# Row means taken along by the output projections, and centred rows made in one instruction, in a two-layer perceiver block

## The chip, the cores and the metric

The kernel runs on one core of a Trainium2 chip. The metric is the device time of one execution in microseconds. A core has a matrix engine (TensorE, PE in the rows, with its weight loads as PEld), a vector engine (VectorE, DVE), a scalar engine for activations (ScalarE, ACT), GpSimd (POOL), and SyncE (SP), which here only issues DMA transfers. They run their own instruction streams in order and wait for each other on semaphores.

## The reference, cut to what matters

A residual stream `x` of 2 x 32 tokens with 512 features passes six blocks, each of which reads a layer norm of it. The change touches the last three of them and what lies between:

```python
x = x + _L1_xattn_ref(_layernorm(x), ctx_4096, mask, Wq, Wk, Wv, Wo, q_norm_w, k_norm_w)
x = x + _L1_attn_ref(_layernorm(x), Wq, bq, Wk, bk, Wv, bv, Wo, bo)
x = x + _L1_ffn_ref(_layernorm(x), W, b, A, B, gate_w, gate_b)

def _layernorm(x, axis=-1, eps=1e-05):
    m = jnp.mean(x, axis=axis, keepdims=True)
    v = jnp.var(x, axis=axis, keepdims=True)
    return (x - m) / jnp.sqrt(v + eps)
```

The first is cross-attention: 32 query heads of 128 features in 8 groups, 512 context positions for each of the 2 batches, and an output projection `out @ Wo.T` from 4096 to 512 features. The second is an attention among the 32 heads of each token, with an output projection from 512 to 512. The third is a linear layer `x @ W.T + b` plus a low-rank term whose rank (8, 16, 32 or 64) a small softmax gate picks for each token.

## The kernel before

In this part of the kernel the 64 tokens stand twice on the 128 partitions: partitions 0 to 63 hold features 0 to 255 of each token and partitions 64 to 127 hold features 256 to 511 (`x2`, a view of `xw`, 128x256). All matmuls here are float32, and the trace records each of them as two.

**Cross-attention.** One loop over 16 units (8 groups of heads x 2 batches). For each unit PE makes scores (L591), DVE adds the mask and finds the row's minimum (L932), ACT takes the exponential (L1171), DVE divides by the sum (L939, L940), PE transposes the probabilities (L601), ACT copies them out of PSUM (L1180), PE multiplies them by the values (L610) and DVE copies the result into `otx` (L924). PE runs three units deep, so that the engines work on different units at a time. The output projection, `out_heads(g)` (L579), takes one weight item of 1 MB per group of heads and accumulates in PSUM bank 7. It is called for two groups at a time: after units 5, 9 and 13, and for the last two groups behind the loop. The items come through a ring of five slots; the last three wait until a slot is free.

**The norm between two blocks** is `add_both` and `centre` on DVE (L739 and L729 to L734): add the projection from PSUM to `x2`, take statistics of each half, copy each half's statistics to the other half, combine them, add the epsilon for the variance, and subtract the mean into `xn2`. The division by the standard deviation is not done there: POOL raises the variance to the power -0.5 (L1248), and the first instruction that reads a projection of `xn2` multiplies by it. `turn_x2` on PE (L364) transposes `xn2`, ACT copies that to `xT` (L1184), and the projections of the next block follow (`project`, L371; L670 for the low-rank factor and the gate).

**Between them PE multiplies a constant tile**: `warm(name, bank)` (L348) issues a number of bf16 128x512 matmuls whose result nobody reads. The table `WARM` gives the number for each place: 11 at `norm4` and 11 at `norm5`, which stand between the end of an output projection and the transposes of the next centred rows, 3 behind each pair of transposes, 2 at `rank`.

**After the second centre** the path runs over the gate: matmul L670, DVE L999 and L1000, ACT L1206, DVE L1005 to L1011 (the masked low-rank activations `xm`), a PE transpose (L677), a DVE copy (L1016), two PE matmuls (L680), and the last DVE instruction (L1018), whose result is stored.

**Loads.** When the projection of keys and values is done (semaphore `kv_unit_done`), SP issues the five last weight matrices (`l1w`, 1 MB each), the block `late` with biases and low-rank factors, and then, each when its ring slot is free, the last three items.

Of the kernel before, what the change touches and what calls it, by code (L numbers as in the profile page):

```python
# [19 lines left out]
ALU = mybir.AluOpType  # L20
ACT = mybir.ActivationFunctionType
# [26 lines left out]

L_AG, L_BT, L_ROWS, L_QKB, L_N = 0, 272, 784, 1296, 2064

SLOT = 2048
SLOTS = 5
(I_WK, I_WQ, I_WV, I_WO, I_W1A, I_W2A, I_SH, I_W1B, I_W2B, I_W3, I_SW3, I_XQ, I_XO) = (
# [8 lines left out]

WARM = [("first", 60), ("norm4", 11), ("turn4", 3), ("soft2", 9), ("pv2", 1), ("lo", 3), ("move", 2), ("norm5", 11), ("turn5", 3), ("rank", 2)]
UNITS, TILES = 32, 8
# [12 lines left out]
raw_in8 raw_in9 raw_in10 raw_in11 raw_in12 raw_in13 raw_in14 raw_in15 raw_in16 raw_in17 mask_in  # L77
x_up late_in l1w_in0 l1w_in1 l1w_in2 l1w_in3 l1w_in4 out_done
slot0 slot1 slot2 slot3 slot4 item_used high_done low_done
# [14 lines left out]

def build(nc, x_d, cst_d, fb_d, rw_d, ctx_d, kv_d, items_d, mask_d, late_d, l1w_d, out_d):
    with ExitStack() as ctx:
# [46 lines left out]
        DVE_SPLIT_AFTER = {6: (12, 13), 14: (14, 15), 18: (16,), 21: (17,)}  # L143
        l1w = [lastw[:, i, :].rearrange("p (k n) -> p k n", k=KC) for i in range(5)]
        otx = lastw[:, 5, :].rearrange("p (h t) -> p h t", t=T)
        late = lastw[:, 6:8, :].rearrange("p a n -> p (a n)")[:, 0:L_N]

# [31 lines left out]
        lp, at = r2[:, 2048:2560], r2[:, 2560:3072]  # L179
        of = lastw[:, 5, 0:256].rearrange("p (i t) -> p i t", i=4)  # L180

        xm, xmT = lastw[0:T, 5, 256:320], lastw[0:T, 5, 320:384]

# [64 lines left out]
        @block.sync  # L248
        def _(sp):
            def load_item(i):  # L250
                if i >= SLOTS:
                    sp.wait_ge(s["item_used"], i - SLOTS + 1)
                if i == SLOTS - 1:
                    sp.wait_ge(s["mix_done"], 1)
                sp.dma_start(slot(i), items_d[i]).then_inc(s[f"slot{i % SLOTS}"], 16)

            def load_raw(i):
                key, lo, n = PIECES[i]
                if key == ("w", 2):
                    wait_low(sp, 11)  # L260
                if key == ("w", 3):
                    sp.wait_ge(s["q2_ready"], B)
                sp.dma_start(raw[key][:, lo:lo + n], kv_d[key[1] + 2 * (key[0] == "w")][:, lo:lo + n])\  # L263
                  .then_inc(s[f"raw_in{i}"], 16)

            for i in range(8):
                load_raw(i)
            sp.dma_start(x[:, :], x_d).then_inc(s["x_in"], 16)
            sp.dma_start(cst[:, :], cst_d).then_inc(s["cst_in"], 16)
            for b in range(B):  # L270
                sp.dma_start(ctxn[:, 4 * b:4 * b + 4, :], ctx_d[:, 4 * b:4 * b + 4, :]).then_inc(s[f"ctx_in{b}"], 16)
                if b == 0:
                    for i in range(8, 12):
                        load_raw(i)
            load_raw(12)
            load_raw(13)
            load_item(0)
            for i in range(1, 4):
                load_item(i)
            sp.dma_start(rw_t[:, :], rw_d).then_inc(s["rw_in"], 16)  # L280
            for i in range(4, 9):
                load_item(i)
                if i == 6:
                    load_raw(14)
                    load_raw(15)
                if i == 7:

                    sp.wait_ge(s["item_used"], I_WO + 1)
                    sp.dma_start(fb[:, :], fb_d).then_inc(s["fb_in"], 16)
            load_raw(16)  # L290
            load_raw(17)
            for i in range(9, ITEMS - 8 + SLOTS):
                load_item(i)
            sp.wait_ge(s["kT_psum"], KUNITS)
            for g in range(4):
                sp.dma_start(nmask[S * g:S * g + S, :], mask_d).then_inc(s["mask_in"], 16)
            sp.wait_ge(s["kv_unit_done"], UNITS)
            for i in range(5):
                sp.dma_start(lastw[:, i, :], l1w_d[i]).then_inc(s[f"l1w_in{i}"], 16)
            sp.dma_start(late, late_d).then_inc(s["late_in"], 16)  # L300
            for i in range(ITEMS - 8 + SLOTS, ITEMS):
                load_item(i)
            sp.wait_ge(s["fin_ready"], 1)
            sp.dma_start(out_d[:, 0:256], xw[0:T, 0:256]).then_inc(s["out_done"], 16)
            sp.wait_ge(s["out_done"], 32)
# [3 lines left out]
        def _(pe):  # L309
# [262 lines left out]
            def out_heads(g):  # L572
                i = I_XO + g
                item(i)
                pe.wait_ge(s["otx_ready"], 2 * g + 2)
                w = slot(i).rearrange("p (j n) -> p j n", j=GH)
                for j in range(GH):
                    for h in range(2):
                        mm = pe.matmul(halves(7)[h], otx[:, GH * g + j, :], w[:, j, 256 * h:256 * h + 256],  # L579
                                       start=(g == 0 and j == 0), stop=(g == KVH - 1 and j == GH - 1),  # L580
                                       skip_group_check=True)
                mm.then_inc(s["item_used"], 1)

            for k in range(NU + 3):
# [28 lines left out]
                if u in (5, 9, 13):  # L613
                    for g in (u // 2 - 2, u // 2 - 1):
                        out_heads(g)
            for g in (KVH - 2, KVH - 1):
                out_heads(g)

# [5 lines left out]
            for n, i, done in ((0, 0, "lq_done"), (1, 1, "lk_done"), (2, 2, "lv_done")):  # L624
                pe.wait_ge(s[f"l1w_in{i}"], 16)
                project(n, xT, l1w[i]).then_inc(s[done], 1)

# [33 lines left out]
            pe.wait_ge(s["of_ready"], 1)  # L661
            project(4, of, l1w[3]).then_inc(s["ly_done"], 1)


            warm("norm5", 0)
            turn_x2(5)
            warm("turn5", 0)
            pe.wait_ge(s["xT_ready"], 5)
            for kc in range(KC):
                mm = pe.matmul(ps[0:T, 4, 0:68], xT[:, kc, :], late[:, L_AG + 68 * kc:L_AG + 68 * kc + 68],  # L670
                               start=(kc == 0), stop=(kc == KC - 1))
            mm.then_inc(s["xa_done"], 1)
            pe.wait_ge(s["l1w_in4"], 16)
            project(3, xT, l1w[4], stop=False)
            warm("rank", 0)
            pe.wait_ge(s["xm_ready"], 1)
# [8 lines left out]
        def _(dve):  # L685
# [40 lines left out]

            def centre(n):

                link(dve.bn_stats(st_own, x2))  # L729
                dve.tensor_copy(st_other[0:T, :], st_own[T:P, :])  # L730
                link(dve.tensor_copy(st_other[T:P, :], st_own[0:T, :]))
                link(dve.bn_aggr(mv2, st12))
                dve.tensor_scalar(ve2, mv2[:, 1:2], LN_EPS, None, ALU.add).then_inc(s["var_ready"], 1)  # L733
                dve.tensor_scalar(xn2, x2, mv2[:, 0:1], None, ALU.subtract).then_inc(s["xn_ready"], 1)  # L734
                dve.wait_ge(s["rstd_ready"], n + 1)
# [207 lines left out]
            for u in range(NU - 2, NU):  # L943
                out_copy(u)
            dve.wait_ge(s["x_up"], 1)
            dve.wait_ge(s["item_used"], ITEMS)
            add_both(7)


            centre(4)  # L950
            dve.wait_ge(s["late_in"], 16)
# [30 lines left out]
            for f in range(2):  # L982
# [5 lines left out]
                   .then_inc(s["lo_ready"], 1)  # L988
            link(dve.tensor_tensor(x2, x2, rows[:, 0:256], ALU.add))
            dve.wait_ge(s["ly_done"], 1)  # L990
            add_both(4)


            centre(5)
            before = sc[0:T, 72:80]
            dve.memset(before[:, 0:1], 0.0)
            link(dve.tensor_tensor(x2, x2, rows[:, 256:512], ALU.add))
            dve.wait_ge(s["xa_done"], 1)
            link(dve.scalar_tensor_tensor(gsc, ps[0:T, 4, 64:68], rstd, cst[0:T, C_GB:C_GB + 4], ALU.mult, ALU.add))  # L999
            dve.tensor_reduce(rz[0:T, 0:1], gsc, AX_X, ALU.max, negate=True).then_inc(s["ge_in"], 1)  # L1000
# [10 lines left out]
            dve.scalar_tensor_tensor(xm.rearrange("p (i j) -> p i j", j=8),  # L1011
                                     ps[0:T, 4, 0:64].rearrange("p (i j) -> p i j", j=8), inv,
                                     f.unsqueeze(2).to_broadcast([T, 8, 8]), ALU.mult, ALU.mult)\
# [8 lines left out]
        def _(act):  # L1022
# [143 lines left out]

            NU = KVH * B
            for u in range(NU + 2):
                if u < NU:
                    act.wait_ge(s["pmax_ready"], u + 1)  # L1170
                    act.activation(pb[u % 3], pb[u % 3], ACT.Exp, bias=pmx[:, u:u + 1], scale=-1.0,  # L1171
                                   accum_out=psm[:, u:u + 1]).then_inc(s["pexp_done"], 1)
# [169 lines left out]
```

## Time and profile before

| | |
|---|---|
| median of 3 runs | 246.63 us (246.36 to 246.81) |
| the profiled execution, its own time | 246.12 us |
| its span, first to last instruction | 243.9 us |
| PE busy | 234.3 us, 96% of the span |
| DVE busy | 110.0 us, 45% |
| ACT busy | 107.3 us, 44% |
| POOL busy | 30.0 us, 12% |
| granted TensorE clock, mean | 0.998 |
| HBM read | 52.44 MB |

The span is what the trace covers; 2.2 us of the execution's own time lie outside it. Busy shares are means over the whole span. A matmul of the constant tile counts as busy PE like any other, so PE's 96% does not say that its work is all needed. What a change of one stage is worth is read from that stage: which of the waits there ends last.

### The profile page before, as it was taken

Reading aid. Unit: us, or ns where it says so; the run is one execution under the profiler, and the core shown is the slowest. Engines: PE = TensorE matmul, PEld = TensorE weight load, DVE = VectorE, ACT = ScalarE, POOL = GpSimd, SP = SyncE. Lnnn points to the kernel's source line nnn. Section 1 sums busy time; section 2 is a strip of 40 time slices with the busy share of each in tenths; the row PEclk is TensorE's granted clock in tenths of the full one; section 3 lists DMA queues with packets and bytes.
Section 4 is the critical chain, followed back from the end, with each engine's and each line's share of the span. In section 5 each row is a group of like instructions: output and inputs, shape, how many; then the busy total and the mean of one; then the engine's idle time right before and its main releaser. Section 6 shows DMA issues by size and latency. Waiting matters only on the chain.

```text
span 243.9 us, 4459 instructions
## 1 busy us (share of the span) xinstructions
PE 234.3 (96%) x1759; PEld 158.0 (65%) x1764; DVE 110.0 (45%) x320; ACT 107.3 (44%) x293; POOL 30.0 (12%) x49
## 2 busy tenths in 40 slices
PE   7989989999999999999999999999999999999894
PEld 7568757678454566533788888875776776756451
DVE  2689654635473532433314420016644444027642
ACT  5578313736544230732698852225643424002100
POOL 1000000242201030333134320000000000010000
PEclk9999999999999999999999999999999999999999
DMA  6999948909799999889950001009969150000000
GB/s 207 326 404 420 417 189 301 382 9 379 227 383 360 424 426 420 367 309 424 429 226 0 0 4 43 3 0 336 427 273 300 46 175 0 3 0 1 5 3 22
DMA packets 9525, 52.86 MB, mean 217 GB/s; under 512 B 1248, under 2 KB 1504, under 8 KB 4000
## 3 DMA queue, kind: packets, MB, share of 16 engines
q1 hardware_dynamic: 9424, 52.51, 55.7%
q8 instruction: 14, 0.23, 0.4%
q10 hardware_dynamic: 80, 0.07, 0.1%
q14 instruction: 7, 0.06, 0.1%
HBM read 52.44 MB, written 0.13 MB: 215 GB/s over the span
## 4 chain that ended last, share of the span: by engine, by line
PE 85%; DVE 7%; DMA 3%; SPq 1%; issue 1%; ACT 1%; POOL 0%; ACTq 0%; POOLq 0%
PE ps L333 29%; PE ps L610 6%; PE ps L579 6%; PE ps L470 6%; PE ps L558 6%; PE ps L591 5%; PE ps L371 5%; PE ps L348 4%; PE ps L520 3%; PE ps L342 3%; PE ps L601 3%; DMA kT<-in_kv 3%; SPq L263 1%; DVE wsp L712 1%; PE ps L548 1%
## 5 line engine op out<-in xcount | busy, mean ns | idle before, releaser
L333 PE MATMUL ps<-wsp,cts 128*128 128x512 f32 x384 | 97.2, 401 | 1.5 <-DVE wsp L712 1.3
L333 PEld LDWEIGHTS ps<-wsp,cts 128*128 128x128 f32 x384 | 69.6, 188 | 19.6 <-issue 2.5
L932 DVE CUSTOM_DVE_ANT_0 r<-ps,kn 128x512 f32<-128x512 f32 x16 | 11.1, 691 | 29.2 <-PE ps L591 29.2
L1171 ACT ACTIVATE r<-r,sc 128x512 f32<-128x512 f32 x16 | 11.6, 724 | 21.5 <-DVE sc L932 21.5
L702 DVE TENSOR_SCALAR kn<-kn,sc 128x128 f32<-128x128 f32 x64 | 13.9, 280 | 14.6 <-POOL sc L1222 14.6
L1048 ACT ACTIVATE ksq<-kn 128x128 f32<-128x128 f32 x64 | 19.0, 298 | 0.5
L1053 ACT ACTIVATE V<-ps 128x512 f32<-128x512 f32 x16 | 9.5, 595 | 19.6 <-PE ps L333 19.5
L610 PE MATMUL ps<-r,V 128*128 128x128 f32 x128 | 17.0, 277 | 0.1
L1222 POOL TENSOR_TENSOR sc<-sc 128x4 f32<-128x4 f32 x16 | 16.6, 1039 | 1.3
L591 PE MATMUL ps<-kT,r 128*128 128x512 f32 x32 | 16.5, 602 | 0.0
L610 PEld LDWEIGHTS ps<-r,V 128*128 128x128 f32 x128 | 15.5, 192 | 0.5 <-ACT r L1180 0.5
L470 PE MATMUL ps<-ring,xT 128*64 128x512 f32 x64 | 14.8, 598 | 0.0
L579 PE MATMUL ps<-ring,lastw 128*64 128x256 f32 x128 | 14.7, 382 | 0.0
L558 PE MATMUL ps<-ring,xT 128*64 128x512 f32 x64 | 14.4, 597 | 0.0
L1040 ACT ACTIVATE kn<-ps 128x512 f32<-128x512 f32 x16 | 9.5, 595 | 10.5 <-PE ps L333 10.5
L601 PEld LDWEIGHTS ps<-cst,r 128*128 128x128 f32 x64 | 7.8, 141 | 8.8 <-issue 4.6
L1031 ACT ACTIVATE kT<-ps 128x512 f32<-128x512 f32 x16 | 9.4, 589 | 7.0 <-PE ps L342 7.0
L1218 POOL TENSOR_SCALAR sc<-sc 128x4 f32<-128x4 f32 x16 | 4.6, 288 | 64.0 <-ACT ksq L1048 63.1
L1248 POOL TENSOR_TENSOR sc<-sc 128x1 f32<-128x1 f32 x2 | 1.2, 578 | 90.8 <-DVE sc L733 90.8
L1048 ACT ACTIVATION_READ_ACCUMULATOR ksq<-kn 128x1 f32 x64 | 12.0, 187 | 0.0
L579 PEld LDWEIGHTS ps<-ring,lastw 128*64 128x64 f32 x128 | 8.8, 137 | 4.5
L1180 ACT ACTIVATE r<-ps 128x512 f32<-128x512 f32 x16 | 9.3, 579 | 4.8 <-PE ps L601 4.8
(209 smaller groups left out, 279.9 us busy)
## 6 DMA issues: line engine op xcount, KB each, us to landing
ring<-in_items SPq DMA_DIRECT2D x34, 1024.0 KB, 8.9
lastw<-in_l1w SPq DMA_DIRECT2D x5, 1024.0 KB, 9.0
kT<-in_kv SPq DMA_DIRECT2D x12, 256.0 KB, 5.9
V<-in_ctx SPq DMA_DIRECT2D x2, 1024.0 KB, 9.7
kT<-in_kv SPq DMA_DIRECT2D x4, 512.0 KB, 10.0
r<-in_fb SPq DMA_DIRECT2D x1, 1408.0 KB, 5.7
lastw<-in_late SPq DMA_DIRECT2D x1, 1032.0 KB, 14.8
V<-in_kv SPq DMA_DIRECT2D x2, 512.0 KB, 9.8
```

Source lines behind the costliest of these rows:

```text
L333: mm = pe.matmul(bank(u % 2), a, w, start=(kc == 0 and q == 0), stop=(kc == KC - 1 and q == 2))
L371: mm = pe.matmul(halves(n)[h], lhs[:, kc, :], w[:, kc, 256 * h:256 * h + 256], start=(start and kc == 0), stop=(stop and kc == KC - 1), sk ...
L470: mm = pe.matmul(ps[T * h:T * h + T, n, :], xT[:, 2 * a + k, :], w[:, k, h, :], start=(a == 0 and k == 0), stop=(a == 1 and k == 1))
L558: mm = pe.matmul(ps[T * h:T * h + T, (3, 4, 6, 7)[m], :], xT[:, 2 * a + k, :], w[:, k, h, :], start=(a == 0 and k == 0), stop=(a == 1 and ...
L579: mm = pe.matmul(halves(7)[h], otx[:, GH * g + j, :], w[:, j, 256 * h:256 * h + 256], start=(g == 0 and j == 0), stop=(g == KVH - 1 and j ...
L591: pe.matmul(bank(SBANKS[k % 3]), qTx[:, g, b, :], kT[:, g, b, :], start=True, stop=True).then_inc(s["sx_done"], 1)
L601: mm = pe.transpose(ps[:, (2, 5)[u % 2], P * j:P * j + P], pb[u % 3][:, P * j:P * j + P], ident)
L610: mm = pe.matmul(ps[:, 3 + u % 2, 0:P], V[:, g // 4, 4 * b + j, HD * (g % 4):HD * (g % 4) + HD], ptb[u % 2][:, P * j:P * j + P], start=(j ...
L702: ins = dve.tensor_scalar(cols, cols, rk[v % 2][:, g:g + 1], None, ALU.mult)
L1048: ins = act.activation(ksq[:, head], kn[:, k % 3, head], ACT.Square, scale=float(HD ** -0.5), accum_out=kms[k % 2][:, g:g + 1])
L1171: act.activation(pb[u % 3], pb[u % 3], ACT.Exp, bias=pmx[:, u:u + 1], scale=-1.0, accum_out=psm[:, u:u + 1]).then_inc(s["pexp_done"], 1)
L1222: pool.tensor_tensor(rk[k % 2], kms[k % 2], nhalf, ALU.pow).then_inc(s["rk_ready"], 1)
```

## The change

The mean of a projection's output row is itself a projection: with the mean of each weight row as an additional output column, the matmul gives the sum and its mean together. The change uses that in two places.

- The weight items of the last two groups of cross-attention and of the last attention output get a layout of 257 columns for 256. ACT computes the extra column (`row_mean`): four copies of 128x512 into a scratch area with an accumulated sum, then one small strided copy. It does so inside the attention loop, ahead of units 9 and 13 and ahead of the last copy of probabilities.
- Those two items no longer pass through the ring; they and the attention output weights are loaded in runs of 1 KB for 8 KB, as the first loads behind `kv_unit_done`. The last linear layer's weights take over the place of one of them, so that their load is issued only when the cross-attention's last output matmul is done. The low-rank and gate factors get a load and a place of their own.
- The matmuls of the last two groups accumulate in bank 1 by themselves. The six groups before them are added to `x2` and centred while PE still works on the last two (`add_both(7)`, `centre_rest`). Behind PE one DVE instruction makes the centred rows: (PSUM - its mean column) + what was centred before (`centre_with`). The statistics for the variance are taken from the centred rows after that, and the addition to `x2` comes last; PE's second projection waits for it (`x_summed`), as it writes the same bank.
- `norm4` and `norm5` go from 11 matmuls of the constant tile to 5.

```diff
-WARM = [("first", 60), ("norm4", 11), ("turn4", 3), ("soft2", 9), ("pv2", 1), ("lo", 3), ("move", 2), ("norm5", 11), ("turn5", 3), ("rank", 2)]
+WARM = [("first", 60), ("norm4", 5), ("turn4", 3), ("soft2", 9), ("pv2", 1), ("lo", 3), ("move", 2), ("norm5", 5), ("turn5", 3), ("rank", 2)]
...
             sp.wait_ge(s["kv_unit_done"], UNITS)
-            for i in range(5):
+            for i in range(2):
+                sp.dma_start(last_w[i][:, :, 0:256], items_d[ITEMS - 2 + i].rearrange("p (a n) -> p a n", n=256))\
+                  .then_inc(s[f"last_in{i}"], 16)
+            for i in range(3):
                 sp.dma_start(lastw[:, i, :], l1w_d[i]).then_inc(s[f"l1w_in{i}"], 16)
             sp.dma_start(late, late_d).then_inc(s["late_in"], 16)
-            for i in range(ITEMS - 8 + SLOTS, ITEMS):
+            sp.dma_start(ag_sb, ag_d).then_inc(s["ag_in"], 16)
+            sp.dma_start(wo1[:, :, 0:256], l1w_d[3].rearrange("p (a n) -> p a n", n=256)).then_inc(s["l1w_in3"], 16)
+            for i in range(ITEMS - 8 + SLOTS, ITEMS - 2):
                 load_item(i)
+            sp.wait_ge(s["item_used"], ITEMS)
+            sp.dma_start(lw[:, o4:o4 + SLOT], l1w_d[4]).then_inc(s["l1w_in4"], 16)
...
+            def out_last(i):
+
+                g = KVH - 2 + i
+                pe.wait_ge(s[f"last_in{i}"], 16)
+                pe.wait_ge(s["row_means"], i + 1)
+                pe.wait_ge(s["otx_ready"], 2 * g + 2)
+                for j in range(GH):
+                    for h in range(2):
+                        mm = pe.matmul(halves(1, 0, HALF)[h], otx[:, GH * g + j, :], last_w[i][:, 2 * j + h, :],
+                                       start=(i == 0 and j == 0), stop=(i == 1 and j == GH - 1), skip_group_check=True)
                 mm.then_inc(s["item_used"], 1)
...
             for n, i, done in ((0, 0, "lq_done"), (1, 1, "lk_done"), (2, 2, "lv_done")):
                 pe.wait_ge(s[f"l1w_in{i}"], 16)
+                if n == 1:
+                    pe.wait_ge(s["x_summed"], 1)
                 project(n, xT, l1w[i]).then_inc(s[done], 1)
...
-            def centre(n):
-                link(dve.bn_stats(st_own, x2))
+            def row_stats(src):
+                link(dve.bn_stats(st_own, src))
                 dve.tensor_copy(st_other[0:T, :], st_own[T:P, :])
                 link(dve.tensor_copy(st_other[T:P, :], st_own[0:T, :]))
                 link(dve.bn_aggr(mv2, st12))
+
+            def centre_rest():
+
+                row_stats(x2)
+                link(dve.tensor_scalar(xn2, x2, mv2[:, 0:1], None, ALU.subtract))
+
+            def centre_with(n, k):
+
+                dve.scalar_tensor_tensor(xn2, ps[:, k, 0:256], ps[:, k, 256:257], xn2, ALU.subtract, ALU.add)\
+                   .then_inc(s["xn_ready"], 1)
+                dve.wait_ge(s["xn_ready"], n)
+                row_stats(xn2)
                 dve.tensor_scalar(ve2, mv2[:, 1:2], LN_EPS, None, ALU.add).then_inc(s["var_ready"], 1)
-                dve.tensor_scalar(xn2, x2, mv2[:, 0:1], None, ALU.subtract).then_inc(s["xn_ready"], 1)
+                dve.tensor_tensor(x2, ps[:, k, 0:256], x2, ALU.add).then_inc(s["x_summed"], 1)
                 dve.wait_ge(s["rstd_ready"], n + 1)
...
             dve.wait_ge(s["x_up"], 1)
+            dve.wait_ge(s["item_used"], ITEMS - 2)
+            add_both(7)
+            centre_rest()
             dve.wait_ge(s["item_used"], ITEMS)
-            add_both(7)
-            centre(4)
+            centre_with(4, 1)
...
             link(dve.tensor_tensor(x2, x2, rows[:, 0:256], ALU.add))
+            centre_rest()
             dve.wait_ge(s["ly_done"], 1)
-            add_both(4)
-            centre(5)
+            centre_with(5, 4)
+            dve.wait_ge(s["x_summed"], 2)
...
+            def row_mean(src):
+
+                for j in range(4):
+                    act.activation(junk[j], src[:, 2 * j:2 * j + 2, 0:256], ACT.Copy, scale=1.0 / D,
+                                   accum_out=src[:, 2 * j, 256:257]).then_inc(s["mean_step"], 1)
+                means[0] += 4
+                act.wait_ge(s["mean_step"], means[0])
+                pair = src.rearrange("p (j h) n -> p h j n", h=2)
+                act.activation(pair[:, 1, :, 256], pair[:, 0, :, 256], ACT.Copy).then_inc(s["row_means"], 1)
+
+            means = [0]
             for u in range(NU + 2):
+                if u in (9, 13):
+                    act.wait_ge(s[f"last_in{u // 4 - 2}"], 16)
+                    row_mean(last_w[u // 4 - 2])
+                if u == NU + 1:
+                    act.wait_ge(s["l1w_in3"], 16)
+                    row_mean(wo1)
```

Left out: the new layout of the weight area, the projection of the last attention output written out with 257 columns (`wo1`, bank 4), and the low-rank and gate matmul L670, which moves from bank 4 to bank 0 and reads `ag_sb`.

## Rows read from the trace of the kernel before

**Rows 1.** The page: chain that ended last, shares of the span by engine.
```profile
PE 85%; DVE 7%; DMA 3%; SPq 1%; issue 1%; ACT 1%; POOL 0%; ACTq 0%; POOLq 0%
```

**Rows 2.** The same chain in order of time, 203 to 244 us: start, duration, what.
```profile
211.47 3.60 PE ps L579 x32
...
215.24 2.32 PE ps L348 x10
...
231.41 1.95 PE ps L371 x16
...
233.52 2.32 PE ps L348 x10
...
239.05 0.54 PE ps L348 x2
```

**Rows 3.** Timeline, first centre: start, duration, engine, line, [idle before <- releaser].
```profile
215.19 0.42 DVE L739 TENSOR_TENSOR xw<-ps,xw 128x256 f32<-128x256 f32 x1 [3.39 <-PE ps L579]
...
215.65 0.43 DVE L729 BATCH_NORM_STATS2 sc<-xw 128x6 f32<-128x256 f32 x1
...
216.74 0.15 DVE L733 TENSOR_SCALAR sc<-sc 128x1 f32<-128x1 f32 x1
216.81 0.34 DVE L734 TENSOR_SCALAR xnw<-xw,sc 128x256 f32<-128x256 f32 x1
216.97 0.60 POOL L1248 TENSOR_TENSOR sc<-sc 128x1 f32<-128x1 f32 x1 [73.42 <-DVE sc L733]
217.21 0.33 PEld L364 LDWEIGHTS ps<-cst,xnw 128*128 128x128 f32 x2
...
220.45 0.48 DVE L956 SCALAR_TENSOR_TENSOR r<-ps,sc,lastw 128x256 f32<-128x256 f32 x1 [3.30 <-PE ps L371]
```

**Rows 4.** Timeline, second centre and what follows it.
```profile
233.48 0.42 DVE L739 TENSOR_TENSOR xw<-ps,xw 128x256 f32<-128x256 f32 x1 [2.94 <-PE ps L371]
...
235.32 0.56 POOL L1248 TENSOR_TENSOR sc<-sc 128x1 f32<-128x1 f32 x1 [17.42 <-DVE sc L733]
...
235.92 0.42 DVE L997 TENSOR_TENSOR xw<-xw,lastw 128x256 f32<-128x256 f32 x1 [0.48 <-issue]
...
237.45 0.21 DVE L999 SCALAR_TENSOR_TENSOR sc<-ps,sc,cst 64x4 f32<-64x4 f32 x1 [1.10 <-PE ps L670]
...
239.04 0.28 DVE L1011 SCALAR_TENSOR_TENSOR lastw<-ps,sc 64x64 f32<-64x64 f32 x1
239.52 0.11 PEld L677 LDWEIGHTS ps<-cst,lastw 64*64 64x64 f32 x1 [0.42 <-DVE lastw L1011]
```

**Rows 5.** Timeline, SP's load issues and ACT around L579 (180.48 and 205.36 us).
```profile
164.28 2.50 SPq L299 DMA_DIRECT2D lastw<-in_l1w  x5
...
180.71 0.58 ACT L1180 ACTIVATE r<-ps 128x512 f32<-128x512 f32 x1
185.98 0.72 ACT L1171 ACTIVATE r<-r,sc 128x512 f32<-128x512 f32 x1 [4.69 <-DVE sc L932]
...
209.66 0.60 ACT L1180 ACTIVATE r<-ps 128x512 f32<-128x512 f32 x1 [4.83 <-PE ps L601]
```

**Rows 6.** Groups of ACT instructions by line and shape: busy us, mean ns of one.
```profile
L1064 ACT ACTIVATE cts<-kT 128x512 fp32r<-128x512 f32 x8 | 4.7, 624 | 2.8 <-DMA kT<-in_kv 2.8
...
L1206 ACT ACTIVATE sc<-sc 64x4 f32<-64x4 f32 x1 | 0.3, 297 | 1.4 <-DVE sc L1000 1.4
```

**Rows 7.** DMA: packets of 2 to 8 us; issues of 182 to 200 us, median us to landing.
```profile
DMA packets 934, 1.72 MB, mean 286 GB/s; under 512 B 95, under 2 KB 95, under 8 KB 934
...
ring<-in_items SPq DMA_DIRECT2D x3, 1024.0 KB, 5.2
```

**Rows 8.** Stretches: length, busy us of each engine, granted clock, DMA share, GB/s.
```profile
164.00:180.50 16.50, 16.06 (x96) 11.03 (x94) 10.74 (x37) 9.71 (x22) 0.00 (x0) 1.00 0.93 375
...
224.00:230.00 6.00, 5.07 (x265) 3.70 (x269) 4.85 (x14) 1.56 (x5) 0.00 (x0) 1.00 0.02 5
```

**Rows 9.** Groups of PE instructions by line and shape, 180 to 244 us.
```profile
L646 PE MATMUL ps<-kn,r 32*32 32x17 f32 x128 | 1.7, 187 | 0.4 <-issue 0.3
```

More of the change, by code:

```diff
@@ L47 @@
 FB_EB, FB_SB, FB_SB3, FB_N = 0, 2048, 2304, 2816
-L_AG, L_BT, L_ROWS, L_QKB, L_N = 0, 272, 784, 1296, 2064
+L_BT, L_ROWS, L_QKB, L_N = 0, 512, 1024, 1792
 SLOT = 2048
+HALF = 257
+WIDE = 8 * HALF
 SLOTS = 5
@@ L77 @@
 raw_in8 raw_in9 raw_in10 raw_in11 raw_in12 raw_in13 raw_in14 raw_in15 raw_in16 raw_in17 mask_in
-x_up late_in l1w_in0 l1w_in1 l1w_in2 l1w_in3 l1w_in4 out_done
+x_up late_in ag_in last_in0 last_in1 row_means mean_step x_summed l1w_in0 l1w_in1 l1w_in2 l1w_in3 l1w_in4 out_done
 slot0 slot1 slot2 slot3 slot4 item_used high_done low_done
@@ L92, with build @@
 """.split()
-def build(nc, x_d, cst_d, fb_d, rw_d, ctx_d, kv_d, items_d, mask_d, late_d, l1w_d, out_d):
+def build(nc, x_d, cst_d, fb_d, rw_d, ctx_d, kv_d, items_d, mask_d, late_d, ag_d, l1w_d, out_d):
     with ExitStack() as ctx:
@@ L143, in build @@
         DVE_SPLIT_AFTER = {6: (12, 13), 14: (14, 15), 18: (16,), 21: (17,)}
-        l1w = [lastw[:, i, :].rearrange("p (k n) -> p k n", k=KC) for i in range(5)]
-        otx = lastw[:, 5, :].rearrange("p (h t) -> p h t", t=T)
-        late = lastw[:, 6:8, :].rearrange("p a n -> p (a n)")[:, 0:L_N]
+        lw = lastw.rearrange("p a n -> p (a n)")
+        l1w = [lastw[:, i, :].rearrange("p (k n) -> p k n", k=KC) for i in range(3)]
+        o3, o4 = 3 * SLOT, 3 * SLOT + WIDE
+        wo1 = lw[:, o3:o3 + WIDE].rearrange("p (a n) -> p a n", n=HALF)
+        w_ffn = lw[:, o4:o4 + SLOT].rearrange("p (k n) -> p k n", k=KC)
+        o5 = o4 + WIDE
+        otx = lw[:, o5:o5 + SLOT].rearrange("p (h t) -> p h t", t=T)
+        late = lw[:, o5 + SLOT:o5 + SLOT + L_N]
+        o7 = o5 + SLOT + L_N
+        last_w = [lw[:, o:o + WIDE].rearrange("p (a n) -> p a n", n=HALF) for o in (o7, o4)]
+        ag_sb = r1[:, 2048:2320]
+        junk = [v.rearrange("p (h n) -> p h n", h=2) for v in (r2[:, 2560:3072], ksq[:, :], kn[:, 0, :], kn[:, 1, :])]
         prob, probT = r1[:, 0:512], r1[:, 512:1024]
@@ L179, in build @@
         lp, at = r2[:, 2048:2560], r2[:, 2560:3072]
-        of = lastw[:, 5, 0:256].rearrange("p (i t) -> p i t", i=4)
-        xm, xmT = lastw[0:T, 5, 256:320], lastw[0:T, 5, 320:384]
+        of = lw[:, o5:o5 + 256].rearrange("p (i t) -> p i t", i=4)
+        xm, xmT = lw[0:T, o5 + 256:o5 + 320], lw[0:T, o5 + 320:o5 + 384]
         SBANKS = (6, 0, 1)
@@ L579, in out_heads @@
                         mm = pe.matmul(halves(7)[h], otx[:, GH * g + j, :], w[:, j, 256 * h:256 * h + 256],
-                                       start=(g == 0 and j == 0), stop=(g == KVH - 1 and j == GH - 1),
+                                       start=(g == 0 and j == 0), stop=(g == KVH - 3 and j == GH - 1),
                                        skip_group_check=True)
+                mm.then_inc(s["item_used"], 1)
+            def out_last(i):
[7 more added lines that the diff above has]
+                                       start=(i == 0 and j == 0), stop=(i == 1 and j == GH - 1), skip_group_check=True)
                 mm.then_inc(s["item_used"], 1)
@@ L615, in _ @@
                         out_heads(g)
-            for g in (KVH - 2, KVH - 1):
-                out_heads(g)
+            for i in range(2):
+                out_last(i)
             warm("norm4", 6)
@@ L661, in _ @@
             pe.wait_ge(s["of_ready"], 1)
-            project(4, of, l1w[3]).then_inc(s["ly_done"], 1)
-            warm("norm5", 0)
+            pe.wait_ge(s["row_means"], 3)
+            for kc in range(KC):
+                for h in range(2):
+                    mm = pe.matmul(halves(4, 0, HALF)[h], of[:, kc, :], wo1[:, 2 * kc + h, :], start=(kc == 0),
+                                   stop=(kc == KC - 1), skip_group_check=True)
+            mm.then_inc(s["ly_done"], 1)
+            warm("norm5", 7)
             turn_x2(5)
-            warm("turn5", 0)
+            warm("turn5", 7)
             pe.wait_ge(s["xT_ready"], 5)
+            pe.wait_ge(s["ag_in"], 16)
             for kc in range(KC):
-                mm = pe.matmul(ps[0:T, 4, 0:68], xT[:, kc, :], late[:, L_AG + 68 * kc:L_AG + 68 * kc + 68],
+                mm = pe.matmul(ps[0:T, 0, 0:68], xT[:, kc, :], ag_sb[:, 68 * kc:68 * kc + 68],
                                start=(kc == 0), stop=(kc == KC - 1))
@@ L673, in _ @@
             pe.wait_ge(s["l1w_in4"], 16)
-            project(3, xT, l1w[4], stop=False)
-            warm("rank", 0)
+            project(3, xT, w_ffn, stop=False)
+            warm("rank", 7)
             pe.wait_ge(s["xm_ready"], 1)
@@ L998, in _ @@
             dve.wait_ge(s["xa_done"], 1)
-            link(dve.scalar_tensor_tensor(gsc, ps[0:T, 4, 64:68], rstd, cst[0:T, C_GB:C_GB + 4], ALU.mult, ALU.add))
+            link(dve.scalar_tensor_tensor(gsc, ps[0:T, 0, 64:68], rstd, cst[0:T, C_GB:C_GB + 4], ALU.mult, ALU.add))
             dve.tensor_reduce(rz[0:T, 0:1], gsc, AX_X, ALU.max, negate=True).then_inc(s["ge_in"], 1)
@@ L1011, in _ @@
             dve.scalar_tensor_tensor(xm.rearrange("p (i j) -> p i j", j=8),
-                                     ps[0:T, 4, 0:64].rearrange("p (i j) -> p i j", j=8), inv,
+                                     ps[0:T, 0, 0:64].rearrange("p (i j) -> p i j", j=8), inv,
                                      f.unsqueeze(2).to_broadcast([T, 8, 8]), ALU.mult, ALU.mult)\
@@ L1328 @@
     two = lambda v: np.repeat(v.reshape(2, 256), T, axis=0)
-    late_d = np.concatenate([ag, bt, two(i["L1_attn_bo"]), two(i["L1_ffn_b"]), qkb], axis=1)
+    late_d = np.concatenate([bt, two(i["L1_attn_bo"]), two(i["L1_ffn_b"]), qkb], axis=1)
     nc = _bacc.Bacc("TRN2", target_bir_lowering=False, num_devices=1)
@@ L1333 @@
     for name, a in (("x", x_d), ("cst", cst_d), ("fb", fb_d), ("rw", rw_d), ("ctx", ctx_d), ("kv", kv_d),
-                    ("items", items_d), ("mask", mask_d), ("late", late_d), ("l1w", l1w_d)):
+                    ("items", items_d), ("mask", mask_d), ("late", late_d), ("ag", ag), ("l1w", l1w_d)):
         a = np.ascontiguousarray(a)
```

## The prediction

> **What bounds the kernel now.** I read the page first. The chain of waits that ended last is 85% PE [rows 1], and a share says nothing of a stage, so the next view is that chain in order of time over the last 40 us [rows 2]. The reader should see that PE's last output matmuls of cross-attention (L579) end at 211.47 + 3.60 = 215.07, and that 2.32 us of L348 follow at once: matmuls of the constant tile, no work. The same stands behind the last attention output projection (L371, ends 233.36). The chain counts these as PE work, but they are what PE does while DVE makes the centred rows. Third view, the timeline of the first centre [rows 3]: DVE starts its sum at 215.19 and ends the centred rows at 216.81 + 0.34 = 217.15; PE loads the first transpose's operand 0.06 later, at 217.21, and the warm matmuls end at 215.24 + 2.32 = 217.56. So two things end nearly together: the rows come about 0.2 us before PE is through with its eleven matmuls. Shortening one alone would give little: without the cut in `WARM` DVE's shorter way would be worth nothing, and without DVE's shorter way the cut would be worth 0.2. The change does both, at both centres. The second centre has the same picture [rows 4], with a difference behind it: DVE waits only 1.10 us for PE at L999.
>
> **The change, part by part.** *The first centre.* Behind PE's last output matmul there now stands one DVE instruction. The nearest row is L956, a three-operand instruction of 128x256 out of PSUM: 0.48 [rows 3]. It starts at 215.19, ends at 215.67, and PE may go on at 215.73. PE's own side: five warm matmuls for eleven. The chain holds ten records for eleven in the code; eleven in 2.32 us are 0.211 each, so six fewer are 1.27 us, and they end at 217.56 - 1.27 = 216.29. PE is therefore the later one, with about 0.4 us over DVE, and the transposes come 1.27 us earlier. The matmuls have 257 columns for 256: 3.60/256 = 0.014 us. First term: 1.27 - 0.01 = **1.25 us**.
>
> What moved behind the centred rows has to be ready in time. From the sum to the variance's start on POOL it took 216.97 - 215.19 = 1.78 us; with 0.48 in place of 0.42 for the first instruction it is 1.84, so POOL ends at 215.19 + 1.84 + 0.60 = 217.63. The first reader is L956, which now could start at 220.45 - 1.25 = 219.20 [rows 3]: 1.6 us to spare. The addition to `x2` starts where L734 started, about 0.07 later (216.88), and takes 0.42: 217.30. PE's second projection waits for that; the first ends no earlier than about 219. Both are hidden by PE's first projection; without it they would cost up to 1.6 us.
>
> *The second centre.* The output matmuls grow by 1.95/256 = 0.01 [rows 2], PE again saves 1.27, and its side of L999 falls to 237.45 - 1.26 = 236.19. DVE's side does not fall: L739 to POOL took 235.32 - 233.48 = 1.84, now 1.91 with the longer first instruction, so POOL ends at 233.48 + 1.91 + 0.56 = 235.95, L997 follows 0.04 later and takes 0.42, and L999 can start at 236.44 [rows 4]. It is now DVE that is last, by 0.25, and L999 gains 237.45 - 236.44 = 1.01 us. From there to the end of L1011 nothing changes: 239.04 + 0.28 - 1.01 = 238.31. Before, the operand of L677 was loaded 0.20 behind L1011's end, while two warm matmuls filled PE from 239.05 to 239.59 [rows 2, 4]; I read that as PE being last by 0.14 against the 0.06 of the first centre. PE's side is now 239.52 - 1.26 = 238.26, DVE's 238.31 + 0.06 = 238.37: gain 1.15. If the 0.20 is latency, it is 1.01. I take **1.10 us**; with the DVE instruction at 0.42 it would be 0.06 more.
>
> *Work moved ahead of PE's end.* The first sum with `centre_rest` takes what L739 to L734 took, 217.15 - 215.19 = 1.96 less the 0.07 of L733. It fits into DVE's wait of 3.39 us before L739, and at the second centre 1.5 us (without the sum) fit into 2.94 [rows 3, 4]. Without that cover they would cost 1.9 and 1.5.
>
> *Row means on ACT, three times.* The trace has no copy of 128x512 with a sum out of SBUF. Below, the plain copy L1064 at 0.62; above, the exponential L1171 with its sum at 0.72 [rows 5, 6]. Four of them are 2.5 to 2.9; the strided copy of 128x4 I take at L1206's 0.30, and 0.1 for the wait between: 2.9 to 3.3, I take 3.0. Where it stands ACT has nothing to do: PE runs 32 records of L579, and ACT waits 4.69 us after the copy at 180.71 (so again ahead of unit 13) and 4.83 before 209.66 [rows 5]. Queued behind are the exponential of the unit and with it the whole loop; 1.4 us remain. Price: nothing. Without the cover it would be 9.
>
> *Loads in runs of 1 KB.* No row shows such runs. Above: a packet of 1 KB takes as long as one of the 934 in the 6 us from 2 to 8, whose mean is 1.84 KB; 1024 packets then take 6.6 us [rows 7]. Below: nothing lost, 2.8 us for 1.05 MB at 375 GB/s [rows 8]. Even at 6.6 the first two land by 164.3 + 2 + 13.2 = 179.5, where ACT first needs one after 181.3, and the third, behind three whole matrices and the biases, by about 164.3 + 2 + 3 x 6.6 + 11 = 197, where ACT wants it at 204.8 and PE the item behind it after 205.4 [rows 5]. The last linear layer's weights now wait for the last L579, so about 214.9 on, 5.2 us to landing [rows 7]: 220 against a need near 236. Nothing else is queued on SP but the store. The low-rank and gate factors are 0.14 MB among these loads, and L670 keeps its shape in its other bank. Price: nothing.
>
> **Sum.** 1.25 + 1.10 = 2.35. The span goes from 243.9 to 241.55, the profiled execution from 246.12 to 243.77. That execution is 0.51 below the median of 246.63, so the median becomes 246.63 - 2.35 = **244.28**; I say 244.3.
>
> **The clock.** PE is kept at the full clock in this stage: it was granted 1.00 from 224 to 230, where PE was busy 5.07 of 6.00 us [rows 8]. The change takes twelve warm matmuls out, but the time that they filled goes too, and what remains is not thinner than that stretch. If the clock fell to 1.2 GHz at the second centre, PE's stream from 233.52 to 239.59 [rows 2], 6.07 us less the 1.27 taken out, would take twice as long: 244.3 + 4.8 = 249.1. The rule that speaks against the change stands in the Trainium skill, "TensorE: Matmul & The Clock Gate", Part 1: the lower clock is the default, and only activity of the array holds the higher one. This case's trace agrees so far that it shows no fall in these stretches; by the rule taken strictly the time would be that of the clock rival.
>
> **Rivals.**
> - *DVE is the later one by more* (chance 0.16): the scalar operand out of PSUM, which no row shows, makes the new instruction longer. At the first centre 0.4 us are covered; at the second each tenth costs a tenth. At 1.0 for 0.48 the second centre gives 0.6 and the first 1.1: 244.9; with nothing gained at the second, 246.63 - 1.25 = 245.4. Against it: three-operand rows with PSUM stay near 0.48 [rows 3].
> - *The change does not do what it says* (0.05): the rows come no earlier, because the new instruction waits for something else, say a transfer; 246.6. Against it: what its operands need, the earlier centring and the row means, ends 1.4 us or more before PE does.
> - *Slower by the row means* (0.02): ACT, ahead of units 9 and 13 and the last copy, needs R each. Beyond 4.69, 4.69 and 4.83 the loop waits. The gain of 2.35 is gone when 3R - 14.2 = 2.35, at R = 5.5 us, nearly twice my 3.0; at R = 6.5 it gives 244.3 + 5.3 = 249.6. A late load would act the same way.
> - *Slower by the odd width* (0.03): if 257 columns made L579 and the last L371 slower, 3.60 + 1.95 = 5.55 us are exposed; a surcharge of 42% eats the gain, a doubling gives 249.8. Against it: the 17-column matmuls of L646 take 187 ns, less than any wider form on the chain [rows 9], though that does not show 257.
> - *Slower by the clock* (0.04): 249.1, as above.
>
> **How the numbers follow.** My forecast has 0.70 and its own range 243.8 to 244.6: both centres at PE's 1.26 and the rank gap give 244.1, the lower reading of L677 gives 244.4, and the runs shown spread by 0.2 to 0.3 on either side. With the DVE rival 0.86 lie between 243.6 and 245.6, which is my range. A change of this kernel under 0.2% (0.5 us) can't be told from none. Faster 0.86, the same 0.05, slower 0.02 + 0.03 + 0.04 = 0.09.
>
> **What would show it.** Right: five records of L348 (about 1.07 us) behind each of the two projections; the transposes directly behind them and not waiting for DVE; L999 following L997 at once, with PE's L670 already done; ACT's row means inside the three waits, and the loop's QK matmuls at the same spacing. Wrong: PE waiting for the new instruction at either centre, ACT's exponential of unit 9 or 13 coming later behind L579, records of 257 columns longer than 113 ns apiece in the chain, a granted clock below 1.00 before the last matmul, or PE waiting at the second projection or for a load.

## The result and the profile after

The changed kernel took 244.0 us (median of 4 runs, 243.48 to 245.26) beside 246.72 us for the kernel before (4 runs); the ratio is 0.9908, with a 95% interval of 0.988 to 0.9937, so 2.3 us faster (1.6 to 3.0). The two medians lie 2.7 us apart; the text goes by the ratio and its interval. The prediction was 244.3 us, faster by 2.35.

The profiled execution of the changed kernel took 245.26 us, the slowest of the four, with a span of 243.3 us. That is only 0.6 us less than the span before, and the reader must not stop there. The chain of waits that ended last, in order of time, tells where the difference lies (start, duration, what):

```profile
73.21 8.34 DMA ring<-in_items
...
207.26 3.60 PE ps L597 x32
...
213.30 3.62 PE ps L610 x32
216.92 0.16 issue
217.08 1.03 PE ps L366 x4
218.10 0.22 PE ps L382 x2
...
218.97 3.63 PE ps L389 x32
...
231.86 1.98 PE ps L697 x16
...
233.94 0.50 DVE xnw L778
...
236.90 0.23 DVE sc L1051
...
240.10 0.48 DVE xw L1070
```

The lines have new numbers: L597 is what L579 was, L610 the last two groups, L366 the constant tile, L382 the transposes, L389 and L697 are `project` (L697 the last attention output), L1051 is L999, L1070 is L1018. Lines of the same chain before, beside those in [rows 2]:

```profile
180.55 3.60 PE ps L579 x32
...
205.43 3.60 PE ps L579 x32
...
218.42 3.63 PE ps L371 x32
...
240.80 0.48 DVE xw L1018
```

The third pair of groups in the loop starts at 207.26; before it started at 205.43. So this execution was 1.83 us late when the part that the diff rewrites began, in code that it leaves alone: the first key and value loads landed 1.0 us later, and PE waits 0.21 and then 0.51 us for weight items, where before it waited for none (the chain runs through the load of the second, 8.34 us, until 81.55). From that L597 to the last DVE instruction it took 240.58 - 207.26 = 33.32 us; before, 241.28 - 205.43 = 35.85. **This last part, the tail, is 2.53 us shorter.** Two of the other three executions had spans of 241.5 and 241.4; when their tails began is not on record, so they fit this and show no more.

The timeline of the two centres, beside [rows 3, 4]:

```profile
213.54 0.41 DVE L788 TENSOR_TENSOR xw<-ps,xw 128x256 f32<-128x256 f32 x1
...
215.08 0.35 DVE L774 TENSOR_SCALAR xnw<-xw,sc 128x256 f32<-128x256 f32 x1
...
217.03 0.49 DVE L778 SCALAR_TENSOR_TENSOR xnw<-ps,xnw 128x256 f32<-128x256 f32 x1 [1.60 <-PE ps L610]
...
217.94 0.38 PE L382 MATMUL ps<-cst,xnw 128*128 128x128 f32 x2
...
233.94 0.49 DVE L778 SCALAR_TENSOR_TENSOR xnw<-ps,xnw 128x256 f32<-128x256 f32 x1 [1.48 <-PE ps L697]
...
235.85 0.56 POOL L1317 TENSOR_TENSOR sc<-sc 128x1 f32<-128x1 f32 x1 [16.08 <-DVE sc L782]
...
236.26 0.22 PE L708 MATMUL ps<-r,xT 128*64 128x68 f32 x1
...
236.45 0.42 DVE L1049 TENSOR_TENSOR xw<-xw,lastw 128x256 f32<-128x256 f32 x1 [0.41 <-DVE xw L783]
...
236.90 0.21 DVE L1051 SCALAR_TENSOR_TENSOR sc<-ps,sc,cst 64x4 f32<-64x4 f32 x1
```

The first sum and its centring (L788 to L774) run from 213.54 to 215.43, while PE is in L610; DVE then still waits 1.60 us for PE. The new instruction takes 0.49 and is done at 217.52, 0.42 before the transposes start behind the last constant matmul. At the second centre PE's gate matmul (L708) is through at 236.48, and L1051 starts 0.42 later, directly behind L1049: DVE is the later one. What L1049 waits for ahead of that is POOL: the releaser that its row names, L783, was done at 236.03, and POOL's L1317 ends at 236.41. So the way that ends last there is DVE's statistics, the power on POOL and the addition of the bias row.

ACT in the loop, beside [rows 5, 6] (the second row mean, ahead of unit 13, looks the same, and the third has a wait of 2.14 behind it):

```profile
182.54 0.58 ACT L1249 ACTIVATE r<-ps 128x512 f32<-128x512 f32 x1
183.02 0.62 ACT L1223 ACTIVATE r<-lastw 128x512 f32<-128x512 f32 x1
183.63 0.62 ACT L1223 ACTIVATE ksq<-lastw 128x512 f32<-128x512 f32 x1
...
185.59 0.21 ACT L1228 ACTIVATE lastw<-lastw 128x4 f32<-128x4 f32 x1
187.81 0.72 ACT L1240 ACTIVATE r<-r,sc 128x512 f32<-128x512 f32 x1 [2.00 <-DVE sc L981]
```

A row mean takes 185.80 - 183.02 = 2.78 us, and ACT waits 2.00 us more for the next unit's scores. The loop runs on at its old pace: 12.32 us from the second pair of L597 to the third, before and after.

### The profile page after: what moved, and what is told of

It reads as the page before. It is cut to its first block, busy times and chain, and to the rows that moved or that the text cites. A ratio compares the mean times of both kernels' runs of the same rounds, so it can differ in the third digit from the quotient of the medians.

```text
span 243.3 us, 4479 instructions
## 1 busy us (share of the span) xinstructions
PE 231.7 (95%) x1747; PEld 156.8 (64%) x1752; DVE 113.2 (47%) x331; ACT 115.2 (47%) x320; POOL 30.0 (12%) x49
## 4 chain that ended last, share of the span: by engine, by line
PE 79%; DVE 9%; DMA 7%; issue 1%; ACT 1%; SPq 1%; POOL 0%; DVEq 0%; ACTq 0%; POOLq 0%
PE ps L351 30%; PE ps L640 6%; PE ps L576 6%; PE ps L621 5%; PE ps L597 4%; PE ps L389 4%; PE ps L488 4%; DMA ring<-in_items 3%; DMA kT<-in_kv 3%; PE ps L538 3%; PE ps L360 3%; PE ps L631 3%; PE ps L366 2%; PE ps L610 1%; SPq L274 1%
## 5 line engine op out<-in xcount | busy, mean ns | idle before, releaser
L1317 POOL TENSOR_TENSOR sc<-sc 128x1 f32<-128x1 f32 x2 | 1.1, 558 | 89.6 <-DVE sc L782 89.6
L597 PE MATMUL ps<-ring,lastw 128*64 128x256 f32 x96 | 11.0, 382 | 0.0
L631 PE MATMUL ps<-cst,r 128*128 128x128 f32 x64 | 9.8, 275 | 0.5 <-DVE r L989 0.4
```

Source lines behind the costliest of these rows:

```text
L631: mm = pe.transpose(ps[:, (2, 5)[u % 2], P * j:P * j + P], pb[u % 3][:, P * j:P * j + P], ident)
```

## The experiments

Each kernel was timed beside the kernel before. Next to the timed ratio stands the tail of its profiled execution, from the third pair of groups in the loop to the last DVE instruction, as the start of an execution scatters by more than the terms in question (below). The tail is cut into pieces at instructions that all kernels have. The first centre is counted from the end of the last output projection of cross-attention to the first projection behind it, the second from the start of the last attention output projection to the end; between them lie the projections and the attention of the second block. All are us from the chain of one profiled execution each:

| kernel | tail | first centre | between | second centre to the end |
|---|---|---|---|---|
| before | 35.85 | 3.35 | 12.99 | 9.87 |
| changed | 33.32 | 2.05 | 12.89 | 8.72 |
| changed, again | 33.60 | 2.05 | 13.16 | 8.73 |
| only the constant matmuls cut | 35.45 | 3.19 | 12.86 | 9.73 |
| only the new centre | 36.07 | 3.35 | 13.19 | 9.87 |
| the first centre alone | 34.75 | 2.05 | 13.17 | 9.87 |
| bias row earlier | 33.39 | 2.05 | 13.11 | 8.57 |
| the same, 3 constant matmuls | 32.73 | 1.74 | 13.05 | 8.28 |
| the same, none | 32.44 | 1.73 | 12.76 | 8.28 |
| row means made twice | 33.95 | 2.05 | 13.18 | 8.72 |

Where two kernels have the same code at a centre, that piece agrees within 0.01 us; the stretch between scatters by 0.4 us. So the two centres are read from their own columns, and a difference in the tail alone says less.

**The changed kernel again**, nothing edited.

> The changed kernel once more, nothing edited. The trace of the changed kernel is 2.53 us shorter from the third L579 of the loop (before: 205.43 us, after: 207.26) to the last DVE instruction, but 1.83 us later at that L579; the loss lies in the first 82 us, which the diff does not touch (first key and value loads landing 0.99 us later, a ring item 0.8 us). Theory: the tail gains 2.5 us in every execution and the start varies from execution to execution, so the median is 2.5 less what the start costs on average, 2.0 to 2.5 us below before. Rival: the new layout of the inputs slows the start for good, then this kernel's executions scatter by more than 1 us while those of before and of the kernel with only the cut in the constant matmuls stay within 0.5.

Measured: ratio 0.9919 (0.9892 to 0.9947), 2.0 us faster; tail 33.60. The runs of this kernel went from 243.79 to 245.43, those of the kernel before from 245.55 to 248.33. The kernel before scatters as widely, so the rival of a start slowed for good by the new inputs falls as it was put; a loss of a few tenths would not show in these times. The load of a ring item on the chain, for which PE waited in the first profile, stands in the profile of the kernel with the old layout too (next experiment, at 72.57).

**Only the constant matmuls cut**, on the kernel before:

```diff
-WARM = [..., ("norm4", 11), ..., ("norm5", 11), ...]
+WARM = [..., ("norm4", 5), ..., ("norm5", 5), ...]
```

> The kernel before with 5 matmuls of the constant tile for 11 at both places and its old centre. Theory (PE and DVE end nearly together, both have to be shortened): the transposes follow the centred rows, 0.19 us earlier than before at each centre, together 0.2 to 0.5 us faster, so about 246.3 beside 246.7. Rival 1 (PE's constant matmuls are the whole cost): 2.5 us faster. Rival 2 (the gap lets the clock fall): slower by 2 us or more, granted clock below 1.00 before the last matmul.

Measured: ratio 1.0009 (0.999 to 1.0027); tail 35.45, 0.40 less than before. The timing allows at most 0.25 us of gain, so the 0.2 to 0.5 that were expected are not shown by it. The trace has 0.16 us at the first centre and 0.14 at the second; the other 0.1 lies between, where the edit changes nothing. The chain, with DVE's old seven steps in it:

```profile
212.89 3.63 PE ps L579 x32
216.61 0.44 DVE xw L739
...
218.31 0.27 DVE xnw L734
...
219.71 3.63 PE ps L371 x32
```

From the end of L579 (216.52) to the next projection it takes 3.19 us, beside 3.35 before and 2.05 with the whole change. Rival 1 falls: with six matmuls gone, DVE's chain stands in their place. Rival 2 falls too: PE idled 0.94 us at the first centre and 0.95 at the second, and the granted clock was 1.00.

**Only the new centre**, with 11 constant matmuls again:

```diff
-("norm4", 5), ..., ("norm5", 5)
+("norm4", 11), ..., ("norm5", 11)
```

> The changed kernel with 11 matmuls of the constant tile at both places. Theory: DVE's centred rows are ready 1.5 us earlier at the first centre and wait for PE; 0.0 to 0.2 us faster than before, as the only gain left is what lay outside of the two centres. Rival (the DVE chain alone set the time): about 2.3 us faster, like the whole change.

Measured: ratio 0.9994 (0.9973 to 1.0016); tail 36.07. The chain:

```profile
211.88 3.62 PE ps L610 x32
215.50 2.48 PE ps L366 x11
...
218.85 3.63 PE ps L389 x32
...
232.04 1.96 PE ps L697 x16
234.00 2.48 PE ps L366 x11
```

From L610's end to L389 it is 3.35 us again, to the hundredth what it was before, and from L697's start to the end 9.87, the same as before; the 0.22 us by which the tail is longer lie between the two. The rival that DVE alone set the time falls.

**The first centre alone**: 5 at `norm4`, 11 at `norm5`.

> The changed kernel with 5 matmuls at the first centre and 11 at the second. Theory: the first centre's term alone, 1.28 us faster than before by the traces, and 1.1 us slower than the changed kernel. If the two centres were not additive (the second only gains because the first shifted a wait), the difference to the changed kernel would be below 0.6 us.

Measured: ratio 0.9963 (0.9942 to 0.9984), 0.9 us faster (0.4 to 1.4); tail 34.75. From L610's end to L389 2.05 us, as with the whole change, and from L697 to the end 9.87, as before. The two centres add up: 1.30 and 1.15 us by the traces, and by the ratios this kernel is 1.1 us slower than the changed one, as expected.

**The bias row added earlier**, so that it is off the way to the gate:

```diff
             link(dve.tensor_tensor(x2, x2, rows[:, 0:256], ALU.add))
             centre_rest()
+            link(dve.tensor_tensor(x2, x2, rows[:, 256:512], ALU.add))
             dve.wait_ge(s["ly_done"], 1)
...
-            link(dve.tensor_tensor(x2, x2, rows[:, 256:512], ALU.add))
             dve.wait_ge(s["xa_done"], 1)
```

> The changed kernel with the second bias row added to x2 ahead of the last attention output projection, not behind the second centre. Theory (at the second centre DVE is the later one, by the 0.42 us of that addition less what PE needs): the gate's first instruction, now directly behind the addition, comes 0.29 us earlier, when PE's gate matmul ends; behind it the two constant matmuls at rank hold the transpose, so the end gains 0.1 to 0.25 us. Rival (PE is the later one there already): no gain at all. A change in the time of this size is below what the timing can tell; the traces decide.

Measured: ratio 0.9897 (0.9868 to 0.9927); tail 33.39. From L697's start to L1051 4.66 us beside 5.04, so the gate starts 0.38 earlier (0.29 was expected); to the last instruction 8.57 beside 8.72. What the gate waits for is still POOL, whose end releases the small DVE instruction just ahead of it, while PE's gate matmul ends at 236.44. Only 0.15 us arrive, because the transpose then stands behind the constant matmuls at `rank`, whose stream ends at 238.71:

```profile
236.42 0.06 DVE L1049 MEMSET sc<- 64x1 f32 x1 [0.43 <-POOL sc L1317]
236.48 0.21 DVE L1051 SCALAR_TENSOR_TENSOR sc<-ps,sc,cst 64x4 f32<-64x4 f32 x1
...
238.17 0.54 PE ps L366 x2
238.71 0.19 PE ps L715
```

(The last two lines are from the chain.) The rival (PE later already) falls; DVE was the later one, as forecast, with POOL on its way.

**The same with 3 constant matmuls at both centres.**

> The same, with 3 matmuls of the constant tile for 5 at both centres. Theory: five still cover the one DVE instruction with 0.4 us to spare, so that three of them (about 0.65 us) end with it; 0.36 us gained at the first centre, 0.45 at the second, 0.8 us against the changed kernel, 2.8 to 3.3 us against before. Rival (the DVE instruction is the later one already): 0.3 us or less. Rival (clock): slower than the changed kernel, granted clock below 1.00 ahead of the last matmul.

Measured: ratio 0.989 (0.9858 to 0.9921), 2.7 us faster than before; tail 32.73. L610's end to L389 1.74 us (0.31 less than with five), L697's start to the end 8.28 (0.44 less than the changed kernel, of which the earlier bias row has 0.15). That is 0.75 us where 0.8 were expected and the first rival had 0.3 or less; the granted clock was 1.00, so the second falls too. PE now waits for DVE's instruction:

```profile
215.42 0.49 DVE L778 SCALAR_TENSOR_TENSOR xnw<-ps,xnw 128x256 f32<-128x256 f32 x1 [1.60 <-PE ps L610]
...
215.96 0.20 PEld L382 LDWEIGHTS ps<-cst,xnw 128*128 128x128 f32 x2 [0.40 <-DVE xnw L778]
```

**The same with none.**

> The same with no constant matmul at all at both centres: PE idles while DVE makes the centred rows. Theory: the same time as with three, within 0.1 us in the trace, since DVE's instruction is then the later one. Rival (the constant matmuls hold the clock): the granted clock falls to 1.2 GHz behind one of the centres and the time is 2 to 5 us longer than with three.

Measured: ratio 0.9863 (0.9836 to 0.9891), 3.4 us faster than before, the lowest ratio here; tail 32.44. Its two pieces are those of the kernel with three, 1.73 and 8.28. By the ratios it is 0.7 us faster than that kernel, but the intervals overlap, and in the traces the two differ in the start (the third pair of groups begins at 204.97 for 205.65) and between the centres; in what the edit touches, none and three are the same. What matters is the clock. PE's wait at the two centres, and stretches of the trace (length, busy us of each engine, granted clock, DMA share, GB/s):

```profile
215.28 0.44 PE L382 MATMUL ps<-cst,xnw 128*128 128x128 f32 x2 [0.66 <-DVE xnw L778]
...
231.76 0.44 PE L382 MATMUL ps<-cst,xnw 128*128 128x128 f32 x2 [0.67 <-DVE xnw L778]
...
212.00:216.00 4.00, 3.34 (x31) 1.90 (x25) 2.20 (x9) 0.24 (x1) 0.00 (x0) 1.00 0.11 35
...
228.00:232.00 4.00, 3.24 (x53) 1.65 (x53) 2.75 (x9) 0.38 (x1) 0.00 (x0) 1.00 0.00 0
232.00:236.00 4.00, 3.90 (x32) 2.29 (x30) 2.62 (x17) 0.68 (x2) 0.56 (x1) 1.00 0.02 4
236.00:240.00 4.00, 0.65 (x4) 0.20 (x4) 0.64 (x2) 0.00 (x0) 0.00 (x0) 0.82 0.14 33
```

PE idled 0.66 us at each centre and the granted clock stayed at 1.00. It fell in the last stretch, and there only behind all work: PE's last four matmuls (from 236.21, 0.70 us as always) and the last DVE instruction (until 237.41) came first, and the clock was still 1.00 from 237.4 to 238. The clock rival falls for these gaps. The rule that was set against the change (the Trainium skill, "TensorE: Matmul & The Clock Gate", Part 1: only activity of the array holds the higher clock) agrees with the fall behind the last matmuls. The strict reading of it, which the prediction priced at 249.1 us, does not hold here: in these waits the clock stayed at 1.00.

**The row means made twice**:

```diff
             def row_mean(src):
+                for j in range(4):
+                    act.activation(junk[j], src[:, 2 * j:2 * j + 2, 0:256], ACT.Copy, scale=1.0 / D,
+                                   accum_out=src[:, 2 * j, 256:257]).then_inc(s["mean_step"], 1)
+                means[0] += 4
+                act.wait_ge(s["mean_step"], means[0])
```

> The changed kernel with the four summing copies of each row mean made twice (the results are the same). In the trace of the changed kernel one row mean takes 2.78 us of ACT and leaves 2.00, 2.00 and 2.14 us of its wait. Theory (each place covers 4.7 us and no more): the second four copies, about 2.5 us, make the exponentials of units 9 and 13 and the last copy 0.4 to 0.5 us late each, and the loop passes that on: 0.8 to 1.5 us longer from the first L579 to the end, so 1.0 to 1.7 us faster than before. Rival (the loop has slack beyond that wait): no difference to the changed kernel. Rival (ACT is not covered at all): 7.5 us longer.

Measured: ratio 0.9942 (0.9921 to 0.9963), 1.4 us faster than before and so some 0.6 us slower than the changed kernel; tail 33.95. ACT no longer waits ahead of unit 9:

```profile
181.06 0.58 ACT L1254 ACTIVATE r<-ps 128x512 f32<-128x512 f32 x1
...
186.71 0.21 ACT L1233 ACTIVATE lastw<-lastw 128x4 f32<-128x4 f32 x1
186.82 0.71 ACT L1245 ACTIVATE r<-r,sc 128x512 f32<-128x512 f32 x1
...
188.51 0.72 ACT L1245 ACTIVATE r<-r,sc 128x512 f32<-128x512 f32 x1 [0.41 <-DVE sc L981]
```

The exponential now starts 5.76 us behind the copy ahead of the row mean, for 5.27 in the changed kernel: 0.49 us late, as expected. The loop passes half of that on. From its first pair of groups to L610 the chain has

```profile
180.89 3.60 PE ps L597 x32
...
212.63 3.62 PE ps L610 x32
```

so 31.74 us, for 30.92 both before and in the changed kernel: 0.82 us, of which 0.24 come from each of the first two places and 0.34 from the third. Both rivals fall as they were put: the cover has an end, near where it was reckoned to be, and up to there it is whole. But at the first two places the loop does have some slack behind it, about 0.25 us each, which the expectation had as passed on; the next unit's wait is 0.41 us, where it was 0.89.

## Why the prediction was right

- *PE and DVE end nearly together, and both have to be shortened.* Shown by the two halves: the cut alone takes 0.16 and 0.14 us off the two centres, the new centre alone nothing off either, both together 1.30 and 1.15.
- *The first centre, 1.25.* It gave 1.30: 3.35 us from the last projection to the next before, 2.05 after. The 257th column cost 0.02 (3.62 for 3.60). The forecast had PE later than DVE by about 0.4 there; taking away the constant matmuls that were left gained 0.31 to 0.32.
- *The second centre, 1.10 with 1.01 at the gate.* It gave 1.15 and 1.00: 6.04 us from the projection to the gate before [rows 2, 4], 5.04 after; and 9.87 to the end before, 8.72 after. The reading of the 0.20 us in front of the transpose as PE being last is borne out: the earlier gate gained 0.14 there, and the kernel with the early bias row shows PE last there once more.
- *DVE the later one at the second centre by 0.25.* The gate started 0.42 us behind the end of PE's gate matmul in the first profile. Before, when it waited for PE alone, it started 0.13 behind that end (237.45 behind 237.32), so 0.29 us are DVE's; moving the 0.42 us instruction away gave 0.38. The step was right in kind, its size 0.04 to 0.13 too small. The terms as written add up to 236.41, not 236.44 (and 1.84 + 0.06 is 1.90, not 1.91); the 0.03 that the sum has beyond its terms is what L1051 took to start behind L1049's end.
- *The new instruction at 0.48.* It took 0.49 with its scalar in PSUM.
- *The row means at 3.0 each, free.* 2.78 each, and free: copies with a sum follow each other every 0.61 us, near the lower bound of 0.62. The small strided copy took 0.21 for 0.30.
- *Loads in runs of 1 KB, free.* The first two landed in 7.0 us (median), the first 9 us ahead of its use, and no wait for them shows. The third, the attention output weights, was issued behind the three whole matrices and the factors, as the diff has it; ACT does not wait for it either.
- *The odd width and the clock.* Neither cost anything: L610 and L697 run at the old pace, and the clock held even with no constant matmul.
- *The sum.* 2.35 forecast; 2.45 by the two centres. The tails of the two profiles of the changed kernel, 2.53 and 2.25 us shorter, differ by the stretch between the centres: 12.99 us before, 12.89 in the first profile, 13.16 in the second, and 12.76 to 13.19 in all kernels with the new centre, for 12.99 and 12.86 in the two with the old one. In the second profile PE's stream of small matmuls (L678) has a gap of 0.17 us with no releaser. Why is not settled, nor whether the new centre, which adds DVE work in that stretch, has a part in it.

That 244.0 lies 0.3 us from the 244.3 that was forecast is in part luck. The same kernel timed again had a median of 244.78, outside the 243.8 to 244.6 that the forecast was given for itself, though inside the wider range. What the runs bear out is the saving at the two centres.

What the prediction did not have is the scatter of the start. It spoke of 0.2 to 0.3 us on either side; the kernel before ranged from 245.55 to 248.33 us over 29 runs. The profiles put most of it into the first 120 us, where loads and ring items land sooner or later; in the profiles here the third pair of groups begins anywhere from 204.97 to 207.26 us, with the old layout too. What decides about it was not tried.

## What to carry to other kernels

When a wait is filled with work that nobody reads, the filler and the wait it covers are two bounds in one place: shorten both, and find out with one experiment each which of them is last. A mean that a normalisation needs can come out of the projection as one more column, and what it costs can be put where the engine waits anyway; double that work once to see where the cover ends, and how much of the excess arrives. And where a change touches only the end of a kernel whose start scatters, compare pieces of the trace from a common point, not spans.

## What the runs showed that was not expected

- A start that scatters by about 2 us from execution to execution, with the old layout and the new.
- Without any constant matmul at the two centres PE idled for 0.66 us each time and the granted clock stayed at 1.00 (2.4 GHz), as it did over 0.95 us with the constant matmuls cut and the old centre; the matmuls there bought nothing, and with the earlier bias row the kernel without them has the lowest ratio, 0.9863 (0.9836 to 0.9891).
- Loads in runs of 1 KB into rows of 1028 bytes lost little. Two stretches of the changed kernel's DMA, 169 to 172 us with the two weight items in runs of 1 KB, and 177 to 182 us with whole rows:

```profile
DMA packets 1092, 1.10 MB, mean 367 GB/s; under 512 B 16, under 2 KB 1092, under 8 KB 1092
...
DMA packets 295, 2.12 MB, mean 424 GB/s; under 512 B 32, under 2 KB 32, under 8 KB 66
```

That is 367 GB/s for 424, where the prediction's upper bound had 6.6 us for one item, or some 160 GB/s.
